# Attention: the next group's key/value projections in steps of 128 tokens

**Profile.** How to read it: one execution, slowest core, us unless ns; L and a number is a source line. 1 busy time by engine, 2 the same in 40 slices (tenths; PEclk the granted TensorE clock), 3 DMA queues, 4 the chain that set the end, 5 groups by cost and what they waited for, 6 DMA issues and landing times. The chain is left out here.

```text
span 763.3 us, 13907 instructions
## 1 busy us (share of the span) xinstructions
PE 679.0 (89%) x5313; PEld 529.1 (69%) x5313; DVE 501.2 (66%) x922; ACT 369.1 (48%) x695; POOL 287.3 (38%) x230
## 2 busy tenths in 40 slices
PE   4885699988999889999799898989888889999997
PEld 2774377764677656787555565589745789999986
DVE  4777557866677766778568973326943547677774
ACT  2455145655556655566555555206721534444441
POOL 1375147855586755778554643310001000000000
PEclk9996599999999999999899999979999899999999
DMA  9462822324322135322077451133400304453300
GB/s 256 114 241 67 183 53 61 70 45 103 88 66 65 43 82 123 72 57 54 21 178 193 108 156 56 3 140 113 120 1 24 100 20 143 135 145 130 115 1 27
DMA packets 49086, 71.97 MB, mean 94 GB/s; under 512 B 18414, under 2 KB 30110, under 8 KB 48894
## 3 DMA queue, kind: packets, MB, share of 16 engines
q1 hardware_dynamic: 43710, 64.81, 32.1%
q10 hardware_dynamic: 5312, 6.29, 3.2%
HBM read 40.79 MB, written 5.00 MB: 60 GB/s over the span
## 5 line engine op out<-in xcount | busy, mean ns | idle before, releaser
L536 POOL TENSOR_TENSOR probs_room<-probs_room 128x512 f32<-128x512 f32 x128 | 167.5, 1326 | 149.0 <-PE ps_o L1131 126.4
L635 ACT ACTIVATE probs_room<-ps_e 128x512 f32<-128x512 f32 x256 | 149.5, 599 | 128.1 <-PE ps_e L1111 121.9
L737 DVE TENSOR_REDUCE row_max<-ps_m 128x1 f32<-128x512 f32 (+1 forms) x256 | 169.8, 684 | 58.8 <-PE ps_m L1082 56.3
L1082 PE MATMUL ps_m<-k_stack,q_group 96*128 96x512 f32 (+1 forms) x256 | 118.3, 472 | 14.4 <-DVE row_max L737 9.4
L1111 PE MATMUL ps_e<-q_group,k_stack 99*128 99x256 f32 x512 | 111.0, 304 | 4.0 <-DVE q_group L751 1.8
L1111 PEld LDWEIGHTS ps_e<-q_group,k_stack 99*128 99x128 f32 x512 | 90.9, 197 | 27.6 <-issue 12.1
L507 POOL TENSOR_TENSOR k_rstd<-k_var,minus_half 128x16 f32<-128x16 f32 x32 | 93.8, 2931 | 2.5
L1082 PEld LDWEIGHTS ps_m<-k_stack,q_group 96*128 96x128 f32 x256 | 50.2, 200 | 43.8 <-DVE row_max L737 21.5
L1131 PE MATMUL ps_o<-probs_room,ones_hd 128*32 128x256 f32 x512 | 52.5, 399 | 0.4 <-POOL probs_room L536 0.4
L1121 PE MATMUL ps_o<-probs_room,v_new 128*32 128x256 f32 x512 | 41.5, 419 | 0.0
L971 PE MATMUL ps_kt<-w_group,ctx_T_hi 128*128 128x256 f32 x216 | 39.6, 286 | 0.0
(11 more groups left out here) (357 smaller groups left out, 1429.0 us busy)
## 6 DMA issues: line engine op xcount, KB each, us to landing
k_stack<-k_T_hi SPq DMA_DIRECT2D x128, 128.0 KB, 2.4
k_stack<-k_T_lo SPq DMA_DIRECT2D x64, 128.0 KB, 2.4
down_rows<-L_ffn_down_proj_w SPq DMA_DIRECT2D x8, 704.0 KB
v<-ctx SPq DMA_DIRECT2D x8, 512.0 KB, 5.3
gate_rows<-L_ffn_gate_proj_w SPq DMA_DIRECT2D x8, 512.0 KB, 3.9
up_rows<-L_ffn_up_proj_w SPq DMA_DIRECT2D x8, 512.0 KB, 5.3
x<-L_attn_W_in ACTq DMA_DIRECT2D x14, 256.0 KB, 3.3
w_scratch<-k_stack SPq DMA_DIRECT2D x1, 2048.0 KB, 8.9
```

What stands on the lines that cost most here:

```text
L536: pool.tensor_tensor(prs[:, pair % 2, :], probs(n * UN + 2 * j), probs(n * UN + 2 * j + 1), ALU.add).then_inc(s["pair_ready"], 1)
L635: act.activation(probs(i), ps_e[u % 2][:], ACT.Exp).then_inc(s["p_ready"], 1)
L737: dve.reduce_max(mx[:, t, kb:kb + 1], ps_m[u % 2][:, 0:keys_in(kb)], AX.X).then_inc(s["mx_ready"], 1)
L1082: pe.matmul(ps_m[u % 2][:, 0:m], qg[0:3 * HD, h, t * P:(t + 1) * P], kst[h % 2][0:3 * HD, kb * BK:kb * BK + m], start=True, stop=True).the ...
```

**Timings so far.**

| what | value |
|---|---|
| time, median of 3 runs | 762.68 us (762.41 to 764.03) |
| time of the profiled execution | 765.06 us |
| its span | 763.3 us |
| TensorE busy | 679.0 us (89%) |
| VectorE busy | 501.2 us (66%) |
| ScalarE busy | 369.1 us (48%) |
| GpSimd busy | 287.3 us (38%) |
| TensorE busy in 85 to 485 us by stretches of 30: 210:240, 240:270, 270:300 | 29.35, 27.43, 25.73 us |
| first and last matmul of the attention scores | 85.3 and 485.1 us |

**Reference program.**

```python
# 16 heads of 32, 256 queries; y_main: the first 4080 tokens, y_dca: the last 16
q = _ln((x @ Wq + bq).reshape(b, s1, H, HD), qn_w, qn_b)
kv = jnp.concatenate([y_main @ Wk + bk, y_main @ Wv + bv], axis=-1)
kv = kv.reshape(b, s2, H, 2 * HD)
k = _ln(kv[..., :HD], kn_w, kn_b)          # layer norm of each key over its 32 numbers
v = kv[..., HD:]
ctx = softmax(q @ k.T * SCALE) @ v         # per head
ctx = ctx + ctx_dca                        # a second attention over the 16 last tokens
return ctx @ Wo + bo
```

**Patch.** Each projection of 256 tokens is cut in its two parts of 128 tokens, and each part has a unit of its own. `PART_AT` gives the units of the two parts of each half; in five halves (28, 31, 36, 38, 43) both parts stand in one unit. `HALF_AT`, which VectorE and ScalarE go by when they read the bank, is now 3, 6, 8, 11, 14, 16, 21, 23, 27, 28, 31, 34, 36, 38, 42, 43. The semaphore is raised after the second part. The first group's projections, ahead of the attention, are in the same order as before. `NORM_AT`, `SCALE_AT` and the turns keep their units.

```diff
-        apart = [6 + 13 * k // 5 for k in range(HV)]
-        HALF_AT = [t + (t % 4 == 1) for t in apart]
+        PART_AT = ((2, 3), (4, 6), (7, 8), (10, 11), (12, 14), (15, 16), (18, 19), (20, 23),
+                   (24, 27), (28, 28), (31, 31), (32, 34), (36, 36), (38, 38), (40, 42), (43, 43))
+        HALF_AT = (3, 6, 8, 11, 14, 16, 21, 23, 27, 28, 31, 34, 36, 38, 42, 43)
...
+        def parts_at(t):
+
+            return [(k, i) for k, at in enumerate(PART_AT) for i in range(2) if at[i] == t]
...
-        uses = sorted([(t, 0, k) for k, t in enumerate(HALF_AT)] + [(t + 1, 1, b) for b, t in enumerate(NORM_AT)])
+        uses = sorted([(t[0], 0, k) for k, t in enumerate(PART_AT)] + [(t + 1, 1, b) for b, t in enumerate(NORM_AT)])
...
-            def project(gp, hv, first):
-
-                if hv == 0:
+            def project(gp, hv, t, first):
+
+                if hv == 0 and t == 0:
                     pe.wait_ge(s["wsp_ready"] if first else s["wg_in"], 1 if first else gp * 32)
...
-                if first:
+                if first and t == 0:
...
-                else:
+                if not first and t == 0:
                     bank_read(gp, use_of[0, hv] - 2)
-                for t in range(2):
-                    tok = slice((2 * hv + t) * P, (2 * hv + t + 1) * P)
...
-                last.then_inc(s["kv_ps"], 1)
+                tok = slice((2 * hv + t) * P, (2 * hv + t + 1) * P)
...
+                if t == 1:
+                    last.then_inc(s["kv_ps"], 1)
...
-                        if more and half_at(t) is not None:
-                            project(g + 1, half_at(t), False)
+                        for k, i in parts_at(t) if more else ():
+                            project(g + 1, k, i, False)
```

More of the change, by code:

```diff
@@ L961, in project @@
                 weights = wsp[:, :, :, 0:2 * P] if first else wg
-                if first:
+                if first and t == 0:
                     wait(pe, "v_evac", hv - 1)
                     pe.wait_ge(s["clo_ready"], KC * (hv // 2 + 1))
-                else:
+                if not first and t == 0:
                     bank_read(gp, use_of[0, hv] - 2)
-                for t in range(2):
-                    tok = slice((2 * hv + t) * P, (2 * hv + t + 1) * P)
-                    passes = [(a, w, c) for a, w in ((keep.cTh, 0), (keep.cTl, 0), (keep.cTh, 1)) for c in range(KC)]
-                    for i, (a, w, c) in enumerate(passes):
-                        last = pe.matmul(bank[:, t * 2 * P:(t + 1) * 2 * P], a[:, c, tok], weights[:, w, c, :], start=i == 0, stop=i == len(passes) - 1)
-                last.then_inc(s["kv_ps"], 1)
+                tok = slice((2 * hv + t) * P, (2 * hv + t + 1) * P)
+                passes = [(a, w, c) for a, w in ((keep.cTh, 0), (keep.cTl, 0), (keep.cTh, 1)) for c in range(KC)]
+                for i, (a, w, c) in enumerate(passes):
+                    last = pe.matmul(bank[:, t * 2 * P:(t + 1) * 2 * P], a[:, c, tok], weights[:, w, c, :], start=i == 0, stop=i == len(passes) - 1)
+                if t == 1:
+                    last.then_inc(s["kv_ps"], 1)
             def turn(gp, b, first):
@@ L1208, in _ @@
                 if k < HV:
-                    project(0, k, True)
+                    project(0, k, 0, True)
+                    project(0, k, 1, True)
                 if k == 6:
```

**Estimate beforehand.** The prediction took TensorE to bound the three groups, so only its idle time could be won: 5.7 + 1.5 + 1 - 2.2 = 6 us less, 756.7 us, with a range of 750 to 764.5 us.

**Effect.** The kernel now needs 0.59% more time.

| kernel | median us | ratio to the kernel before, 95% interval |
|---|---|---|
| before, beside it | 762.47 (12 runs) | |
| changed | 767.40 (12 runs) | 1.0059 (1.0031 to 1.0087) |

The change made the kernel slower by 0.59%, some 4.5 us. A ratio and its interval are worked out from the single executions and are not the quotient of the two medians.

The account below looks back on a forecast made before the run.

Parts of the forecast that it names:

- the subtraction of 2.2 us for what the move costs: Turns at 22, 26, 30 and 39 lose the projection ahead, units 44 to 63 become emptier: minus 2.2 us.
- The wait at unit 44 is filled by the last half at 43: Turn of block 5: 1.4 us of its 1.94 us wait filled, 0.5 us of clock kept, 5.7 us in three groups.
- the premise that only idle time can be won: In the three groups TensorE only gets work moved into its idle time, so that idle time is all to win.
- GpSimd's wait goes: Block 7 reduced at unit 45, before its power at 46, ends waits up to 3.2 us: 1.5 us won.
- The early units have room for projections: Parts in units 2 to 4 fill waits for the row maxima, 7.0 us in all: 1 us won.
- The strongest way to the other side: Four uncovered turns wait 1 us each, 12 us against some 7 won: 768 us; chance of slower 0.14.

**Why the prediction was wrong.**

The prediction said 756.7 us, 0.8% faster; measured were 767.4 us, 0.59% slower. A half is one projection of 256 tokens, a turn the transposition of one block of scaled keys.

- **The main cause, which the sum left out: banks held across the cut.** Projections and turns share two PSUM banks in turn. A half cut in two parts takes its bank at the first part and frees it after the second has been copied out; in the changed kernel three uses in each group stand only one unit behind the read of their bank (the turn at 22, the halves begun at 24 and at 28). TensorE waits 1.54, 0.88 and 1.25 us for ScalarE's copy there, 10.9 us in three groups, where the kernel before has no such wait. With just the three halves concerned put back whole at units 22, 24 and 26, all these waits vanished and the ratio to the kernel before fell from 1.0059 to 0.9973, 6.5 us. With the whole middle (units 22 to 42) put back as it was, it fell to 0.9904, 11.8 us. The clock is not the cause: in units 9 to 41 of group 1 it was 1.00 in both kernels, and the mean over the executions was 0.953 against 0.952. What stays open is the share of a slow scaling on VectorE in the wait at unit 22: it took 1.77 us there, 1.1 us more than before the change, and was back at 0.68 us in the runs that freed the banks.
- **The step that failed** was the subtraction of 2.2 us for what the move costs. It named four turns that lose the projection ahead of them in their unit, and priced them together with emptier late units. It never followed the order in which the two banks are used, which the changed list of uses in the diff gives, against the units in which they are read. Of the four turns named (22, 26, 30 and 39), those at 26 and 30 wait no time at all, that at 39 waits 0.29 us, and that at 22 waits 1.54 us, of which only the first 0.45 us could be put down to the scaled keys. The turn at 35, not named, went from 0.46 to 1.18 us since only half a projection is left ahead of it. Moving the tenth to fourteenth half alone, with no held bank, cost 3.2 us (ratio 1.0042). In place of 2.2 us the middle of the move cost 11.8 us.
- **The wait at unit 44 is filled by the last half at 43:** forecast were 1.4 us of idle time and 0.5 us of clock a group, 5.7 us, and the kernel before with only that half moved took 756.32 us, 5.7 us less (3.0 to 8.4 us by the interval). The agreement is luck. The turn's wait did fall from 1.94 to 0.49 us, but waits of the same size came behind it (1.05 us for an exponential and the rest for row maxima), and TensorE's idle time in units 41 to 57 stayed at 16.0 us before and 15.5 us after in three groups. What fell was its busy time, from 67.8 to 63.9 us, by the granted clock, which over the executions rose from 0.952 to 0.962. So the premise that only idle time can be won failed here as well.
- **GpSimd's wait goes,** for which 1.5 us were forecast on top: in the same run it fell from 17.8 to 9.5 us. That it had delayed the later turns does not show: those at units 48 and 52 wait 1.01 + 0.79 us before and 1.18 + 0.57 us with the last half moved.
- **The early units have room for projections:** right, but mis-sized. It was given 1 us, from the waits for row maxima. The first six halves moved alone gave 7.3 us (754.46 us, ratio 0.9904), of which the stretches between unit 57 and unit 25 account for some 3.7 us; units 57 to 9 took one half (1.44 us) more in no more time. Neither those waits nor the profile's busy time measured that room: TensorE counts as busy for 20.34 of 21.30 us in units 57 to 9 before and for 20.62 of 21.19 us with the added half.
- **The strongest way to the other side** was given as 768 us and came within 1 us of the measured time. That is luck: four uncovered turns at 1 us each were not what cost; two uncovered turns, at 35 and 39, cost 1.0 us a group together.

The two ends of the move were worth 7.3 us together against the kernel before. The middle took back 11.8 us.

**What to carry to other kernels.**

Before work is cut in finer steps to fill idle time, write down for each buffer of a small ring the place where it is taken, the place where its last reader is done and the place where it is next taken: a cut that keeps the reader where it is takes the buffer earlier. Here one unit (1.3 to 1.7 us) between the read and the next use was too little in three places, and two were enough. The kernel before has one such place, the turn at unit 39 in the bank of the half at 38, and no wait there: a whole projection stands ahead of the turn in its unit. When a wait has been filled, look at TensorE's idle time in the whole stretch and not at that wait alone: here the waits behind it took the time back. A projection ahead of a turn also hides the wait of that turn; cutting it in half uncovers half of it.

**What the runs showed of the hardware.**

The same scaling on VectorE (128 x 512, both inputs in SBUF) took 0.68 us at some units and 1.17, 1.55 or 1.77 us at others. At unit 21 it took 0.68 us before and 1.77 us after the change: after the change, in group 1, it starts at 226.29 us, 0.06 us after GpSimd started two additions that took 2.96 us, where a pair of them takes 2.52 us elsewhere. An estimate from these figures: half a pair (1.26 us) and then a scaling of 0.68 us end at 228.17 us; the scaling ended at 228.06 us. By the Trainium skill, "SBUF — State Buffer", section "SBUF: two separate sides", a VectorE instruction with two SBUF inputs and a GpSimd instruction that reads SBUF take turns at a port pair that is held for the whole instruction; the traces agree, with 0.68 against 1.77 us. The 1.77 - 0.68 = 1.1 us stand in the chain that the turn at unit 22 waits for, so part of its 1.54 us may be this collision. That was read from the traces and not tried by itself: in the kernels that freed the banks (the three halves put back, or all halves whole) this scaling took 0.68 us again.

The granted clock moves the thin part of a group, units 41 to 57, by 2 us and more from one group to the next: 25.7 to 28.3 us in one execution of the kernel with whole halves, for equal work. In the kernel before, the turn at unit 44 of group 1 waits 1.94 us, and in the 3 us behind it the granted clock was 0.63; in the changed kernel the dip came later (windows of 3 us: busy us of TensorE matmul, TensorE weight load, VectorE, ScalarE and GpSimd, granted clock, DMA share, GB/s):

```profile
265.00:268.00 3.00, 3.00 (x25) 2.92 (x24) 2.47 (x5) 1.84 (x4) 2.92 (x4) 1.00 0.00 0
268.00:271.00 3.00, 2.50 (x34) 1.64 (x33) 1.96 (x7) 1.71 (x4) 2.17 (x1) 1.00 0.00 0
271.00:274.00 3.00, 1.79 (x17) 1.04 (x9) 2.28 (x4) 2.83 (x6) 2.54 (x2) 1.00 0.11 23
274.00:277.00 3.00, 1.97 (x11) 1.65 (x15) 1.96 (x3) 0.25 (x1) 2.92 (x3) 0.62 0.85 197
277.00:280.00 3.00, 3.00 (x30) 1.69 (x30) 0.83 (x2) 2.22 (x4) 1.87 (x2) 0.81 0.32 107
```

With only the last half moved, two groups had no dip in units 41 to 57 (clock 1.00) and took 25.71 and 25.72 us, and the third dipped (0.88) and took 28.04 us; a window in the dip:

```profile
369.00:372.00 3.00, 3.00 (x27) 1.22 (x26) 0.69 (x1) 1.94 (x3) 2.33 (x1) 0.58 0.00 0
```

In the kernel before all three groups dipped (0.88, 0.94, 0.88), and in the changed kernel, with the last half in the same place, all three as well (0.88, 0.88, 0.94). Filling the wait at unit 44 is therefore not enough to be rid of the dip, and a gain of 2 us in such a stretch has to be read from many executions, not from one.
